# Token-sum kernel with its own-expert products in float32r and its closing additions over two of three sums

## The diff under test

There are ten own experts: 8, 15, 22, 29, 36, 43, 50, 57, and the last two. The other 54 are added in HBM in their order. The one-hot matrices and two parts of each own output (the upper bits by a mask, and the rest) are float32r; for the eight spread experts they are made within the pipeline, the matrix in four quarters. The products run after the pipeline, in another order over the batches. The last eight additions alternate over two sums; the third sum is loaded, gated and added to x by itself, and the other two follow together. Rows of the sums are numbered so that a partition's eight tokens lie next to each other in HBM.

```diff
-    NPICK = 9
-    ADDED = E - NPICK
+    SPREAD = tuple(range(8, 58, 7))
+    OWN = SPREAD + tuple(range(E - 2, E))
+    ADDED = tuple(e for e in range(E) if e not in OWN)
+    NADD = len(ADDED)
+    NPICK = len(OWN)
+    NSPREAD = len(SPREAD)
+    QUARTER = TOK // 4
+    LOW_BITS = 12
+    CLOSING = 8
...
-        part = arena[:, 0:NACC * B * TPB * H].rearrange("p (a b t h) -> p a b t h", a=NACC, b=B, t=TPB)
...
+        own_ye = late([3, H])
+        own_cut = late([3, H])
+        own_at = TOK // 2 + 6 * H
+        late = region(arena, own_at + NPICK * (TOK + 2 * H), E * EW)
+        part = late([NACC, B, TPB, H])
+        token_f = rden[:, 0, :]
+        mask = rden[:, 1, 0:1].bitcast(I32)
...
+        own = [nc.alloc_sbuf_tensor_at(f"own{n}", [P, TOK + 2 * H], FP32R, offset=arena_at + 4 * (own_at + n * (TOK + 2 * H)))
+               for n in range(NPICK)]
+        def picked(n, c0, c1):
+            return own[n][:, c0:c1]
+        def own_high(n):
+            return own[n][:, TOK:TOK + H]
+        def own_low(n):
+            return own[n][:, TOK + H:TOK + 2 * H]
...
+        def sum_of(i):
+            left = NADD - 1 - i
+            return i % NACC if left >= CLOSING else NACC - 1 - left % (NACC - 1)
+        def adds_before(i, a):
+            return sum(1 for n in range(i) if sum_of(n) == a)
+        fold_order = sorted(range(NACC), key=lambda a: max(i for i in range(NADD) if sum_of(i) == a))
         whole = fold_order[0]
...
-            sp.dma_start(token_sb, token_row.broadcast_to([P, TOK])).then_inc(s_tr, 16)
+                if e == 12:
+                    sp.dma_start(token_sb, token_row.broadcast_to([P, TOK])).then_inc(s_tr, 16)
...
             for a in fold_order:
-                sp.wait_ge(added[a], 16 * adds_before(ADDED, a))
+                sp.wait_ge(added[a], 16 * adds_before(NADD, a))
                 for b in range(B):
                     sp.dma_start(part[:, a, b, :, :],
-                                 sums[a][b * S:(b + 1) * S, :].rearrange("(t p) h -> p t h", p=P)
+                                 sums[a][0:TOK, :].rearrange("(p n) h -> p n h", p=P)[:, TPB * b:TPB * b + TPB, :]
                                  ).then_inc(sum_ld[a][b], 16)
...
+            def high_of_own(n):
+                act.wait_ge(v_cut, n + 1)
+                nc.scalar.activation(own_high(n), own_cut[:, n % 3, :], ACT.Copy).then_inc(a_high, 1)
+            for s in range(E + 3):
+                expert_steps(s // GRP, s % GRP, s < GRP, s >= E)
+                if s - 5 in SPREAD:
+                    high_of_own(SPREAD.index(s - 5))
+            for n in range(NSPREAD, NPICK):
+                high_of_own(n)
...
-            pe.wait_ge(v_pick, NPICK)
+            def late_products(b, n, ready=True):
+                if not ready:
+                    pe.wait_ge(v_pick, 4 * n + 4)
+                    pe.wait_ge(a_high, n + 1)
+                    pe.wait_ge(v_low, n + 1)
+                for t in range(TPB):
+                    of = b * S + t * P
+                    fresh = n == 0 and (t == 0 or b == B - 1)
+                    mm(late_bank(b, t), picked(n, of, of + P), own_high(n), start=fresh, stop=False,
+                       skip_group_check=True)
+                    last = mm(late_bank(b, t), picked(n, of, of + P), own_low(n), start=False,
+                              stop=n == NPICK - 1, skip_group_check=True)
+                return last
             pe.wait_ge(a_xeT, E)
             pe.wait_ge(v_hid, E)
-            for b in range(B):
-                if b == B - 1:
-                    pe.wait_ge(a_hidT, E)
-                for t in range(TPB):
-                    dst = late_bank(b, t)
-                    of = b * S + t * P
-                    for n in range(NPICK):
-                        if (b, t) == (0, 0):
-                            pe.wait_ge(v_low, n + 1)
-                        for y in (own_high, own_mid, own_low):
-                            last = mm(dst, picked[:, n, of:of + P], y[:, n, :], start=n == 0 and y is own_high,
-                                      stop=b < B - 1 and n == NPICK - 1 and y is own_low)
-                if b == B - 1:
-                    for a in fold_order[1:]:
-                        pe.wait_ge(sum_ld[a][b], 16)
-                        for t in range(TPB):
-                            last = mm(late_bank(b, t), ident, part[:, a, b, t, :], start=False, stop=a == fold_order[-1])
+            for n in range(NSPREAD):
+                late_products(0, n, False)
+                late_products(1, n)
+            for n in range(NSPREAD, NPICK):
+                last = late_products(0, n, False)
+            last.then_inc(p_late, 1)
+            pe.wait_ge(a_hidT, E)
+            for n in range(NSPREAD, NPICK):
+                last = late_products(1, n)
+            last.then_inc(p_late, 1)
+            for b in range(2, B):
+                for n in range(NPICK):
+                    last = late_products(b, n)
                 last.then_inc(p_late, 1)
...
-                if not (first and j < 3) and not own:
-                    q = (j - 3) % GRP
-                    dve.wait_ge(p_ye, s - 2)
-                    dve.wait_ge(a_w, s - 2)
-                    if s - 3 >= RING:
-                        a = sum_of(s - 3 - RING)
-                        dve.wait_ge(added[a], 16 * adds_before(s - 3 - RING + 1, a))
-                    V.tensor_scalar(ye_ring[(s - 3) % RING], bank[6 + q % 2][:, 0:H], gatew[:, q:q + 1],
-                                    meta[:, 1, s - 3:s - 2],
+                if not (first and j < 3):
+                    e, q = s - 3, (j - 3) % GRP
+                    dve.wait_ge(p_ye, e + 1)
+                    dve.wait_ge(a_w, e + 1)
+                    if e in OWN:
+                        dst = own_ye[:, OWN.index(e) % 3, :]
+                    else:
+                        i = ADDED.index(e)
+                        dst = ye_ring[i % RING]
+                        if i >= RING:
+                            a = sum_of(i - RING)
+                            dve.wait_ge(added[a], 16 * adds_before(i - RING + 1, a))
+                    V.tensor_scalar(dst, bank[6 + q % 2][:, 0:H], gatew[:, q:q + 1], meta[:, 1, e:e + 1],
                                     ALU.mult, ALU.mult).then_inc(v_ye, 1)
...
+            def token_of_slot(n):
+                e = OWN[n]
                 if n == 0:
                     dve.wait_ge(s_tr, 16)
-                link(V.tensor_copy(token_f[:, n:n + 1], xe[:, j, H + 2:H + 3].bitcast(I32)))
-                V.tensor_scalar(picked[:, n, :], token_sb, token_f[:, n:n + 1], None, ALU.is_equal).then_inc(v_pick, 1)
...
-            def add_sum(b, a):
-                dve.wait_ge(sum_ld[a][b], 16)
-                return V.tensor_tensor(part[:, whole, b, :, :], part[:, whole, b, :, :], part[:, a, b, :, :], ALU.add)
+                dve.wait_ge(v_meta, e + 1)
+                link(V.tensor_copy(token_f[:, n:n + 1], meta[:, 2, e:e + 1].bitcast(I32)))
+            def pick_tokens(n, c0, c1):
+                V.tensor_scalar(picked(n, c0, c1), token_sb[:, c0:c1], token_f[:, n:n + 1], None,
+                                ALU.is_equal).then_inc(v_pick, (c1 - c0) // QUARTER)
+            def cut_of_own(n):
+                dve.wait_ge(v_ye, OWN[n] + 1)
+                if n >= 3:
+                    dve.wait_ge(a_high, n - 2)
+                V.tensor_tensor(own_cut[:, n % 3, :].bitcast(I32), own_ye[:, n % 3, :].bitcast(I32),
+                                mask.broadcast_to([P, H]), ALU.bitwise_and).then_inc(v_cut, 1)
+            def low_of_own(n):
+                dve.wait_ge(v_cut, n + 1)
+                V.tensor_tensor(own_low(n), own_ye[:, n % 3, :], own_cut[:, n % 3, :],
+                                ALU.subtract).then_inc(v_low, 1)
+            link(V.memset(mask, -(1 << LOW_BITS)))
+            for s in range(E + 3):
+                if s < E and s % RING == 0:
+                    clear()
+                expert_steps(s)
+                for n, e in enumerate(SPREAD):
+                    if s == e + 1:
+                        token_of_slot(n)
+                        pick_tokens(n, 0, QUARTER)
+                    elif s == e + 2:
+                        pick_tokens(n, QUARTER, 2 * QUARTER)
+                    elif s == e + 4:
+                        cut_of_own(n)
+                    elif s == e + 5:
+                        low_of_own(n)
+                    elif s == e + 6:
+                        pick_tokens(n, 2 * QUARTER, 3 * QUARTER)
+                    elif s == e + 7:
+                        pick_tokens(n, 3 * QUARTER, TOK)
+            for n in range(NSPREAD, NPICK):
+                cut_of_own(n)
+                token_of_slot(n)
+                low_of_own(n)
+                pick_tokens(n, 0, TOK)
...
+            def first_sum(b):
                 dve.wait_ge(sum_ld[whole][b], 16)
                 if b < 2:
                     link(add_late(b))
-            link(gated(B - 1))
```

(73 more changed lines are left out.)

## What the kernel has to compute

```python
x = x + ga * attention(layernorm(x) * (1 + ca) + sa)
h = layernorm(x) * (1 + cb) + sb
probs = softmax(h @ router.T); topw, topi = top_k(probs, 8); topw /= sum(topw)
# xe[e, c]: row of the token in slot c of expert e (e < 64, c < 128)
g, u = split(xe @ gate_up)              # per expert, 256 -> 2 x 96
ye = (silu(g) * u) @ down               # per expert, 96 -> 256
y[token] = sum over its 8 picks of topw * ye[expert, slot]
out = x + gb * y
```

## Baseline

| | |
|---|---|
| median of 3 runs (lowest to highest) | 306.01 us (301.93 to 307.37) |
| profiled execution, its own time / its span | 304.2 us / 302.4 us |
| busy: PE, PEld, DVE, ACT, POOL | 275.8, 203.9, 203.4, 158.4, 157.3 us |
| granted TensorE clock, mean | 0.964 |
| chain that ended last, largest shares | PE 57%, DVE 14%, issue 8%, DMA 8% |

### Its profile

One profiled execution on the slowest core, in us unless ns is written; L12 is line 12 of the kernel. 1 busy time (PEld: TensorE's weight loads), 2 busy tenths in 40 slices (PEclk: granted clock), 3 DMA queues, 4 the chain that ended last, 5 costly groups with the idle time before them and its releaser, 6 DMA issues.

```text
span 302.4 us, 7008 instructions
## 1 busy us (share of the span) xinstructions
PE 275.8 (91%) x2094; PEld 203.9 (67%) x2094; DVE 203.4 (67%) x627; ACT 158.4 (52%) x462; POOL 157.3 (52%) x154
## 2 busy tenths in 40 slices
PE   6999999998999899798875789999999999999992
PEld 3468477665675577466532378888888887778881
DVE  3397776878778885972362157776777779991196
ACT  4437268634874398344523256666666665790000
POOL 1820000002455454667577776788887878888100
PEclk9598999999999999997996899999999999999999
DMA  6890099999999996999295559999999999666964
GB/s 211 274 334 7 17 284 331 334 379 342 228 280 319 302 282 195 312 335 262 80 319 199 161 137 250 226 196 159 159 158 182 161 168 142 88 70 72 233 221 139
DMA packets 63657, 64.61 MB, mean 214 GB/s; under 512 B 5069, under 2 KB 60562, under 8 KB 63632
## 3 DMA queue, kind: packets, MB, share of 16 engines
q1 hardware_dynamic: 52928, 49.07, 57.4%
q0 software_dynamic: 10704, 15.24, 26.9%
HBM read 35.93 MB, written 28.84 MB: 214 GB/s over the span
## 4 chain that ended last, share of the span: by engine, by line
PE 57%; DVE 14%; issue 8%; DMA 8%; ACT 7%; POOL 3%; SPq 1%; ACTq 0%; DVEq 0%; POOLq 0%
PE bank L1280 11%; PE bank L1294 8%; PE bank L953 6%; PE bank L1271 4%; PE bank L965 3%; DVE rmax L1430 3%; POOL slot_rows L612 3%; PE bank L1059 2%; DMA arena<-sum 2%; PE bank L1288 2%; PE bank L1029 2%; PE bank L1027 2%; PE bank L1013 2%; ACT arena L684 2%; PE bank L1024 2%
## 5 line engine op out<-in xcount | busy, mean ns | idle before, releaser
L603 POOL DMA_INDIRECT slot_rows<-stage x48 | 47.3, 985 | 32.2 <-PE bank L984 5.6
L1280 PE MATMUL bank<-arena,stage 128*128 (+1 forms) x256 | 53.1, 329 | 0.0
L637 POOL DMA_INDIRECT sum<-kz,stage x26 | 40.3, 1549 | 10.2 <-issue 5.7
L1280 PEld LDWEIGHTS bank<-arena,stage 128*128 128x128 f32 x256 | 40.2, 190 | 0.9 <-issue 0.2
L1294 PE MATMUL bank<-arena,stage 96*128 (+1 forms) x128 | 40.3, 397 | 0.0
L854 ACT ACTIVATE stage<-bank 128x256 f32<-128x256 f32 x64 | 24.5, 383 | 23.4 <-PE bank L1271 23.0
L1430 DVE TENSOR_REDUCE rmax<-bank 128x2 f32<-128x512 f32 (+1 forms) x48 | 30.5, 685 | 4.7 <-PE bank L984 4.3
L1651 DVE SCALAR_TENSOR_TENSOR stage<-stage,bank 128x96 f32<-128x96 f32 x64 | 16.2, 253 | 21.1 <-ACT stage L864 19.9
L592 POOL COPY stage<-slot_idx 128x16 uint32<-128x16 uint32 x2 | 0.4, 196 | 57.5 <-DVE slot_idx L1529 57.5
L637 POOL DMA_INDIRECT sum<-stage x17 | 26.3, 1546 | 6.2 <-issue 4.3
L1271 PE MATMUL bank<-cst,stage 128*128 128x128 f32 x128 | 25.1, 277 | 2.6 <-DMA stage<-slot_rows 2.2
(11 more groups left out here) (209 smaller groups left out, 596.2 us busy)
## 6 DMA issues: line engine op xcount, KB each, us to landing
slot_rows<-zero_row SPq DMA_DIRECT2D x8, 1040.0 KB, 12.6
stage<-slot_rows SPq DMA_DIRECT2D x64, 130.0 KB, 3.2
arena<-in_gate_up SPq DMA_DIRECT2D x10, 768.0 KB, 13.4
arena<-in_down SPq DMA_DIRECT2D x5, 768.0 KB, 16.4
sum<-zero_row SPq DMA_DIRECT2D x3, 1152.0 KB, 12.5
arena<-sum SPq DMA_DIRECT2D x12, 256.0 KB, 5.7
arena<-in_gate_up SPq DMA_DIRECT2D x2, 864.0 KB, 7.7
arena<-in_wmod SPq DMA_DIRECT2D x1, 1024.0 KB, 6.2
```

Of the source, the lines that this page charges most:

```text
L603: pool.indirect_dma_start(slot_rows, bass.IndirectOffsetOnAxis(ap=idx[:, t, k:k + 1], axis=0), src[:, t, :], None, bounds_check=last_slot, ...
L637: pool.indirect_dma_start(sums[a], where, ye_ring[e % RING], None, compute_op=ALU.add).then_inc(added[a], 16)
L1280: last = mm(bank[2 + q % 2][:, 0:GU + 1], xeT[:, q % 2, k * CAP:(k + 1) * CAP], expert_w[:, s - 1, k * (GU + 1):(k + 1) * (GU + 1)], start ...
```

## On the chip

Change in run time: +2.1%.

The changed kernel took 310.48 us (median of 10 runs, 307.15 to 312.55), the kernel before 305.9 us (301.22 to 307.84) beside it. Ratios and their intervals in this document compare executions in the chip's faster state alone, while these medians take in all of them, and the last experiment's profile is of a slower execution. The ratio is 1.0212, 95% interval 1.0132 to 1.0292: the change made the kernel slower, and whether by more than 2% stays open. The profiled executions' spans are 308.0 and 302.4 us.

A forecast was written before the change was run, and what follows sets the result against it. TensorE's late products were to bind: 160 at 0.15 us, 24 us, ending near 295.5, then the last batch's fold and store to near 300.5. Profiled 302.4 becomes about 300, median 306.0 about 303.0, range 295 to 311.

The forecast's parts named there:

- the additions: GpSimd's additions at the end: 54 instead of 55, two alternating sums just sufficing, end about 0.5 us earlier.
- The last landing and load: Loads of the sums before VectorE's last fold: 2 MB instead of 3 MB, about 6 us, fold from about 285.5.
- The fold: VectorE's fold of the sums at the end: near 10 us, with a 2.6 us store ending at 298, 4 to 5 earlier.
- The pipeline: Pipeline before the products: matrices spread out, steps a little slower, end near 271.5 us, about as before.
- The products: TensorE's late products after the pipeline: 160 at 0.15 us each, 24 us, ending near 295.5, the binding chain.
- the way to a slower end that was named: TensorE's late products: float32r at 0.24 us each, ending near 310, kernel about 318 us; slower by over 2% had 0.17.

The follow-up runs named there:

- the last experiment: Changed kernel with the closing rule undone and the old final fold put back, float32r own experts and new row numbering kept; ratio 1.0003 to the kernel before.

## Afterwards

### Why the prediction was wrong

**Main cause.** The kernel became 2.1% slower because its last eight additions into HBM take 6.5 us longer (21.29 us from the ninth last to the last instead of 14.77), and the two-part fold that this pays for returns only 0.3 us after them. With the rule for the last eight additions and the new fold both taken out, and the ten float32r experts kept, the ratio to the kernel before was 1.0003 (0.9931 to 1.0076). With the rule alone taken out, the additions were as fast as before (14.82 us), but the ratio stayed at 1.0121 (1.0024 to 1.0219), as the two-part fold then stands at the end and takes 27.1 us from the last addition on instead of 22.8. Put alone into the old kernel, the rule gave 21.68 us and a ratio of 1.0165; 2.7 us of that delay are an accident of that kernel, where the rule begins with two additions in a row to one sum.

**The step that failed: the additions.** The prediction took their end as 0.5 us earlier, at about 279.1 us, on the grounds that two alternating sums leave "just the time that an addition needs to land". The last addition started at 285.58. Two intervals of 1.85 us are 3.7, and a landing indeed took 3.75 to 4.0 us once the load was over, but 0.7 us more passed until GpSimd started the next addition to that sum (1.4 once): starts of the same sum at 276.37, 281.09 and 285.58 are 4.72 and 4.49 apart. With the load of the first sum held back until the second was complete too, the alternation alone cost 3.1 us (17.88 us from the ninth last addition to the last). Three sums leave 5.5 us, and with the rule alone taken out no addition at the end waited over 0.3 us.

**What the prediction left out.** The first sum's load is moved among the last additions, and 1 MB of reads beside them stretched landings to 5.6 and 7.0 us. With a load of that size put beside three sums, the last eight intervals took 2.5 us longer, 2.0 of them in one wait for a landing. Alternation (3.1) and load (2.5) together make 6.5 measured, 0.9 more than their sum. That two sums leave no slack to take up a late landing would account for this; no run shows it apart.
The Trainium skill, "DMA: Bandwidth & Descriptors", section "Queues, rings and completion order", says that each DMA engine takes turns between the queues that have work for it. These landings agree with that, 3.75 us alone and up to 7.0 beside the load; no run here shows the turns themselves.

**The last landing and load.** From the last addition's start to the first operation of the last fold the prediction allowed about 6.4 us (from about 279.1 to 285.5). It took 9.8: the last addition landed after 5.33 us, beside the loads of the second sum (issued from 286.70 on), and the first part of the last sum came 4.30 us later. By the fold the prediction had the end at 298 us; additions 6.4 us later than it took them and these 3.4 us make that about the measured 308.0.

**The fold.** Its size was right, 10.1 us measured against about 10. What the prediction missed is what it replaced: the old fold was 12.1 us of operations after its last wait, so the most that a fold of 10.1 could give was 2 us. Splitting it in two repeats the gating and the addition to x: with three sums to the end VectorE needed 17.4 us. The early start hides ten operations, 7 us, and eight of the ten are the gating and the addition to x that the split repeats.

**The pipeline.** Its end was forecast near 271.5 us, with steps a little slower; the first product after it came at 269.1. Without the cluster of one-hot matrices TensorE ran 62 matmuls in the ten us from 250, against 53 before, as forecast, but the steps before that were not slower (66 against 64 in the ten us from 220). The load of the token numbers, moved in among the slot rows, held VectorE at the first own expert, as the chain and the timelines of VectorE and GpSimd show:

```profile
182.25 5.51 DMA arena<-in_token_row
```

```profile
187.78 0.15 DVE L1686 CAST rden<-stage 128x1 f32<-128x1 int32 x1 [1.13 <-DMA arena<-in_token_row]
```

```profile
189.88 1.54 POOL L656 DMA_INDIRECT sum<-kz,stage  x1 [2.45 <-DVE kz L1678]
```

GpSimd waited 2.45 us for the next output there (0.70 before), and the one addition fewer brought the ninth last addition only 0.35 us nearer to the first instead of 1.85. No run here takes this load away.

**The products.** They were forecast to bind, at 0.15 us each to 295.5 us. They took 0.12 each and ended at 288.7, 6.7 us before the last fold could start. The term was over-sized because the longer recorded time of a four-byte weight load (192 ns here) was taken to slow the products; 160 loads of 192 ns are 30.7 us, yet they went in one every 0.12 us, overlapping. So the way to a slower end that was named, float32r products at 0.24 us, was not the one that came. (The 318 us put on it do not follow either: products ending near 310, and the 5 us that the prediction had from their end to the kernel's, make 315.) That the median of 310.48 lies within the stated range of 295 to 311 is luck: no step of the forecast led there. The Trainium skill, "TensorE: Matmul & The Clock Gate", section "Weight-path perf modes — Fast Weight Load (FWL) and DoubleRow", says that the fast weight load is on for 128 weights of a type other than FP32. The records of 192 ns here against 97 for bf16 agree with it if these four-byte weights, which the profile lists as f32, count as FP32; the longer load did not set the pace of these products.

### What to carry to other kernels

An accumulation into one place in HBM that waits for its own landing has a period: landing plus the time to the next start, here 4.5 to 4.7 us undisturbed; count how many places in turn cover it at the producer's interval, and keep one to spare. Reads moved ahead "out of the way" can land among writes that something waits for, so price them by the landings beside them. And before a tail is split to start a part of it early, count the operations that the split repeats.

### What the runs showed of the hardware

A float32r product of 128 by 128 with 256 columns took 0.12 us in sequence (160 in 19.5 us), nearly the 0.11 us of the bf16 product (216 in 23.75 us), while its recorded weight load was twice as long (192 against 97 ns). VectorE wrote a one-hot matrix of 128 by 1024 in float32r in 0.75 us, as fast as the bf16 one (0.71 to 0.78).
